# Pass 1: the vector engine's two operations on the keys' last third, two units later

## The edit

In step 1 (pass 1, where the keys in preparation are those of pass 3) the last third's two vector operations are issued at unit 16 in place of 14. All the other steps and thirds stay as they are.

```diff
 def key_split_at(step, i):
     if step == STEPS[0]:
         return FIRST_SPLIT_AT[i]
     if step == STEPS[1]:
         return LEAD_AT["K", i] + 1
-    return K_SPLIT_AT[i] + (THIRD_LATER if step == STEPS[2] else 0)
+    return K_SPLIT_AT[i] + {STEPS[2]: THIRD_LATER, STEPS[3]: 2 * (i == NTH - 1)}.get(step, 0)
```

## The program it belongs to

```python
def xattn(query, ctx, Wq, bq, Wk, bk, Wv, bv, Wo, bo):      # 16 heads of 8; 100 queries, 1444 keys
    q = heads(query @ Wq + bq); k = heads(ctx @ Wk + bk); v = heads(ctx @ Wv + bv)
    attn = softmax(einsum('bhqd,bhkd->bhqk', q, k) * SCALE, axis=-1)
    return join(einsum('bhqk,bhkd->bhqd', attn, v)) @ Wo + bo

x = x + tanh(g_xattn[0]) * xattn(layernorm(x), ctx_768, ...)   # x (32, 100, 128), ctx_768 (32, 1444, 96)
x = x + tanh(g_ffn[0])   * gated_experts(layernorm(x), ...)
x = x + tanh(g_xattn[1]) * xattn(layernorm(x), ctx_768, ...)
x = x + tanh(g_ffn[1])   * mixture_of_experts(layernorm(x), ...)
```

## The kernel as it stood

| what | value |
|---|---|
| time, median of 3 runs | 453.9 us (452.41 to 453.96) |
| the profiled execution's own time | 451.91 us |
| span of its slowest core (core 4) | 449.5 us |
| spans of the 8 cores | 443.6 to 449.5 us |
| PE busy | 417.3 us (93%) |
| DVE busy | 312.5 us (70%) |
| ACT busy | 296.4 us (66%) |
| POOL busy | 161.3 us (36%) |
| chain that ended last | PE 56%, DVE 23%, issue 9%, DMA 5% |

### Profiler output for the unedited kernel

One profiled execution on the slowest core, in us unless ns is written; L12 is line 12 of the kernel. 1 busy time (PEld: TensorE's weight loads), 2 busy tenths in 40 slices (PEclk: granted clock), 3 DMA queues, 4 the chain that ended last, 5 costly groups with the idle time before them and its releaser, 6 DMA issues.

```text
span 449.5 us, 13752 instructions; the slowest of 8 cores (443.6 to 449.5 us)
## 1 busy us (share of the span) xinstructions
PE 417.3 (93%) x5161; PEld 314.9 (70%) x5161; DVE 312.5 (70%) x964; ACT 296.4 (66%) x690; POOL 161.3 (36%) x163
## 2 busy tenths in 40 slices
PE   5888999879999999999999999998998998999996
PEld 4445756567787778686868777776675787677773
DVE  6887678698749783879388865978664435766663
ACT  4528785758856875778586875686787893653331
POOL 2937456262308060626035322620000040475310
PEclk9999998989999999999999999999898999999999
DMA  7667475489164303730194006463994000000000
GB/s 167 106 152 181 95 166 129 121 199 278 36 138 89 101 4 78 157 102 3 27 197 110 6 9 147 108 172 98 252 266 108 4 3 1 1 2 0 1 0 18
DMA packets 23914, 43.05 MB, mean 96 GB/s; under 512 B 8251, under 2 KB 12059, under 8 KB 23723
## 3 DMA queue, kind: packets, MB, share of 16 engines
q1 hardware_dynamic: 23643, 42.16, 39.5%
q10 hardware_dynamic: 208, 0.03, 0.0%
HBM read 31.96 MB, written 10.00 MB: 93 GB/s over the span
## 4 chain that ended last, share of the span: by engine, by line
PE 56%; DVE 23%; issue 9%; DMA 5%; POOL 3%; ACT 2%; SPq 1%; ACTq 0%; DVEq 0%; POOLq 0%
PE o_ps L1303 11%; PE scores L1289 8%; PE slot L1193 8%; DVE over L934 7%; PE slot L1434 5%; PE slot L1229 5%; PE slot L1343 4%; PE scores L1343 4%; DMA kscr<-key_space 4%; DVE mx L930 4%; PE slot L1184 3%; DVE key_space L918 2%; PE slot L1252 2%; DMA ctx<-in_ctxT 1%; PE slot L1224 1%
## 5 line engine op out<-in xcount | busy, mean ns | idle before, releaser
L818 ACT ACTIVATE probs<-scores 128x400 f32<-128x400 f32 (+1 forms) x360 | 169.4, 516 | 49.6 <-PE scores L1289 48.5
L1193 PE MATMUL slot<-k_r,Qm 128*128 128x480 f32 (+1 forms) x312 | 135.1, 466 | 6.8 <-DVE mx L930 2.1
L1289 PE MATMUL scores<-Qp,Kp 99*128 99x200 bf16 (+1 forms) x720 | 115.8, 255 | 2.6 <-issue 2.0
L934 DVE CUSTOM_DVE_ANT_0 over<-slot,over 128x480 f32<-128x480 f32 x104 | 67.5, 649 | 31.0 <-PE slot L1193 30.6
L930 DVE TENSOR_REDUCE mx<-slot 128x1 f32<-128x484 f32 x104 | 68.4, 657 | 29.8 <-PE slot L1193 29.4
L1289 PEld LDWEIGHTS scores<-Qp,Kp 99*128 99x128 bf16 (+1 forms) x720 | 56.8, 103 | 42.1 <-issue 16.7
L1303 PE MATMUL o_ps<-probs,V 128*9 128x100 f32 (+1 forms) x3072 | 83.8, 254 | 2.0 <-issue 1.9
L1303 PEld LDWEIGHTS o_ps<-probs,V 128*9 128x9 f32 (+1 forms) x3072 | 63.5, 92 | 18.7 <-issue 8.0
L1193 PEld LDWEIGHTS slot<-k_r,Qm 128*128 128x128 f32 x312 | 57.9, 192 | 17.8 <-DVE mx L934 8.0
L792 ACT ACTIVATE over<-slot 128x480 f32<-128x480 f32 x104 | 59.9, 576 | 8.8 <-PE slot L1193 8.6
L640 POOL TENSOR_TENSOR key_space<-key_space 128x480 f32<-128x480 f32 (+1 forms) x24 | 26.6, 1108 | 99.8 <-DVE key_space L918 99.8
(11 more groups left out here) (254 smaller groups left out, 602.4 us busy)
## 6 DMA issues: line engine op xcount, KB each, us to landing
Kp<-kscr SPq DMA_DIRECT2D x42, 361.0 KB, 8.1
kscr<-key_space SPq DMA_DIRECT2D x7, 1083.0 KB, 6.5
expert_space<-in_f_wgu SPq DMA_DIRECT2D x1, 3072.0 KB, 17.9
Qp<-qscr SPq DMA_DIRECT2D x48, 50.0 KB, 2.2
ctx<-in_ctxT SPq DMA_DIRECT2D x4, 541.5 KB, 9.2
Kp<-kscr SPq DMA_DIRECT2D x6, 240.0 KB, 4.7
expert_space<-in_f_w SPq DMA_DIRECT2D x1, 1024.0 KB, 10.7
expert_space<-in_f_w SPq DMA_DIRECT2D x2, 512.0 KB, 10.0
```

Of the source, the lines that this page charges most:

```text
L818: nc.scalar.activation(probs[0:w, n % NP_], bank(n)[0:w, 0:QW], ACT.Exp).then_inc(exped, 1)
L934: now_read(nc.vector.tensor_tensor_reduce(more, src[:, 0:NPAIR], more, 1.0, -3.0e38, ALU.add, ALU.max, mx[:, 1, i:i + 1]), step, kind, n)
L1193: last = nc.tensor.matmul(slot[:, 0:CUT[part + 1] - CUT[part]], rounded(Qm[:, j % 2, cols(i // NTH, P)]), rounded(k_r[:, j % 2, CUT[part]: ...
L1289: last = nc.tensor.matmul(bank(unit)[0:KW[n], cols(a, 2 * NQ)], Kp[0:ROWS + SH, nb, g, KS[n]:KS[n] + KW[n]], Qp[0:ROWS + SH, nb, cols(g, 2 ...
```

## A guess before measuring

The matmul engine was taken as the bound over the kernel; 1.8 + 1.1 - 0.8 = 2.1 us gained, so 453.9 - 2.1 = 451.8 us, with a range of 450.3 to 453.8 us.

## Measured

Run time stayed within half a per cent, up by 0.39%.

The changed kernel takes 454.59 us (median of 21 runs) against 453.12 us for the kernel before on the same chips: ratio 1.0039, 95% interval 1.0025 to 1.0053, so about 1.8 us slower (0.0039 x 453.1). The ratio is of the fast executions alone, so it is not quite that of the two medians, which also count a few slow ones. The time lies outside the forecast range, on its upper side.

A forecast was written before the change was run, and what follows sets the result against it.

The forecast's parts named there:

- the two moved operations lie on the path, so 1.8 us are gained: Pass 1, ahead of line 930's maximum: moving 1.9 us of vector work shrinks the stall from 2.2 to about 0.4 us.
- The low clock behind the stall gives 1.1 us back: Pass 1, around the stall's end: clock 0.66 slows forty value products to 1.86 from 1.05 us; without the stop, 1.1 us return.
- 0.8 us of new waits: Pass 1, between the next two maxima and at the two layer normalisations behind: the moved 1.9 us cost about 0.8 us.
- The 0.74 us of idle time of the vector engine: Pass 1, between the next two maxima, where the moved 1.9 us would stand: the vector engine has 0.74 us idle.
- The keys' store: Pass 1: GpSimd ends its part of the third later, but the store is issued only at 106.98 us, over 8 us behind.
- The way to the other side: Unit 16: the pair delays a maximum and both normalisations, the matmul engine stalls about 2 us, its clock falls; about 455 us.

## Afterwards

### Why the prediction was wrong

**The main cause.** The changed kernel is 1.8 us slower, not 2.1 us faster. In pass 1 its matmul engine no longer stalls 1.8 to 2.2 us for a row maximum, but 2.87 us for `fxn`, the normalised tokens of the finished batch, which it is to transpose and which the vector engine makes at the end of a nearly full queue. Around the end of that wait the clock falls on six of the eight cores, and behind it no other wait covers the slow work. From the first key cast of pass 1 to the transposition of `fxn` the kernel before took 13.60 us (mean of the cores), the changed one 13.43. From there to the end of the row maxima it was 14.70 us, and is 15.97: 14.53 on the two cores that kept the full clock, 16.05 to 17.41 on the six at 0.50. With eleven extra products, whose result nobody uses, filled into the wait, all eight cores kept the clock and took 14.53 us, and the loss of the stretch was gone (27.95 us in all against 29.40; 28.30 before). The time of that whole kernel was 1.0016 of the kernel before (0.9993 to 1.0039), too close to 1.0039 to show the recovery by itself. These stretches account for 1.1 us of the 1.8; the rest was not isolated.

**The step "the two moved operations lie on the path, so 1.8 us are gained" failed.** The maximum behind them did end sooner and the 2.2 us stall did vanish. But the wait that a profile names is only the first place at which the matmul engine meets the vector engine's queue. That queue is nearly full from the key cast to `fxn` (12.4 of 13.3 us busy on a full-clock core of the changed kernel), and the two operations were moved within it and not out of it. The trace of the kernel before had the sign of it: on its two full-clock cores the matmul engine waited another 0.94 us for `fxn`, and on the slowest core 0.23 us. Core 2 of the kernel before:

```profile
96.12 0.71 PE L1184 MATMUL slot<-wkv,ctx 96*128 96x128 f32 x4 [2.20 <-DVE mx L930]
...
100.16 0.28 PE L1217 MATMUL slot<-ident,fxn 100*128 100x100 f32 x1 [0.94 <-DVE fxn L319]
```

The two waits are 3.14 us together there; the changed kernel has one of 2.87 us. With the two operations moved behind `fxn`, six units later than before in place of two, `fxn` came 2.6 us sooner than in the changed kernel, the two stretches took 26.34 us, and the kernel 451.34 us, ratio 0.9957 (0.9926 to 0.9987) against the kernel before.

**"The low clock behind the stall gives 1.1 us back": wrong in sign.** The low clock was not removed but moved. Before, it lay mostly between the stall and the transposition, where the matmul engine was going to wait for `fxn` anyway: the six cores with the low clock took 28.5 us for the two stretches, the two without 27.8, so it cost 0.7 us. After, the six cores with it took 29.9 us, the two without 28.0: 1.9 us. Part of the difference is that the low clock lasted 6.8 us on two cores after and on one before. Where it lasted 3.4 us it cost 0.5 us before and 1.5 us after. At full clock the change costs 0.2 us; nearly all of its loss in these stretches is clock.

**"0.8 us of new waits": too small.** One wait of 2.87 us came, where the full-clock cores of the kernel before had 0.94 us. The 0.74 us of idle time of the vector engine that was to take up a part of the moved work was there on one core. Two others had 0.44 and 0.95 us at that place, all three at the low clock; on the other five cores of the kernel before the vector engine went straight through.

**The durations.** The cast cost 1.30 us at its old place and 0.40 us at its new one, but the small operations of the normalisation took over the delay: 1.02 us for one that takes 0.16, 0.68 for one that takes 0.34. What the two operations cost depends on what GpSimd does beside them, and moving them also moves the GpSimd work that they set off.

**What was right.** The keys' store did not move (106.98 us before, 107.00 after, each on its slowest core). The way to the other side that the forecast named, both normalisations delayed, a stall of about 2 us and a low clock behind it, "about 455 us", had the stall, the clock and the time. Its delay hardly came: on the full-clock cores `fxn` was done 13.3 us after the key cast, against 13.0 to 13.2 us before. What changed is that the matmul engine arrived sooner and waited there. A loss of 0.39% falls under "within 0.5%", to which the forecast gave 46 chances in 100, but its range ended at 453.8 us. Its starting point also matters little: 453.9 us from three executions against 453.12 us from 21.

### What to carry to other kernels

Before work is moved away from ahead of a wait, follow the delaying engine's queue on to the next result that the waiting engine needs: if the queue is full up to there, the move must go past that result, or the wait only changes its name. Ask also where a low clock lies: ahead of a wait that comes anyway it was cheap here (0.5 us for 3.4 us of low clock), behind the last wait it was dear (1.5 us for the same), so shifting an equal stall to a later place can lose time.

### What the runs showed of the hardware

- A wait of 2.87 us in the matmul engine came with about 3.4 us (four cores) or 6.8 us (two cores) at a granted clock of 0.50 in one execution, while two cores with the same wait stayed at 1.00. In the kernel before, waits of 1.8 to 2.2 us came with a low clock on six cores, and not on two whose waits were 1.79 and 2.20 us. The Trainium skill, "TensorE: Matmul & The Clock Gate", section "Part 1: The HAM clock gate", names 1.2 and 2.4 GHz as the gate's two levels; the 0.50 and 1.00 here agree.
- Vector operations on 100x1 elements took up to 1.10 us where they met a GpSimd operation of 1.1 us (1.02 to 1.10 us for the longest, 0.50 to 0.87 us for others) and 0.14 to 0.22 us where they did not; maxima that read PSUM (0.65 us) did not change.
- At full clock the stretch from the transposition to `mmax` took 14.5 us in the kernel before, the changed one and all three with extra products (14.49 to 14.54 us on every core whose clock stayed full in it); at the low clock it took up to 17.4 us.
